# A graph-network block on one core: the end of the first pass and the output transfers rearranged

## The chip, the core and the metric

The kernel runs on one core of a Trainium2 chip. The core has five engines that run side by side and meet only through semaphores: TensorE (PE, matrix products into eight PSUM banks), VectorE (DVE), ScalarE (ACT), GpSimd (POOL) and SyncE (SP, which here only issues transfers). Sixteen DMA engines move data between the device memory and the on-chip memory. The metric is the device time of one launch in microseconds (us), the median of several runs.

## The reference

The input is `x` (3125 nodes, 256 features) and 50,000 edges, sorted by their target `dst`, each with a source and one of four types. Cut to what matters:

```python
xn  = layernorm(x)
# graph part: sums over the edges by target node and edge type
u   = xn @ root_w + gnn_b
for r in range(4):
    ssum = segment_sum(where(etype == r, (xn @ rel_w[r])[src], 0), dst)
    cnt  = segment_sum(etype == r, dst)
    u   += ssum / maximum(cnt, 1)
a   = sigmoid([u, xn] @ att_w.T + att_b)
gnn = tanh(u) * a + xn * (1 - a)
# mixing part: keys and values normalized per head, k^T v over all nodes, no softmax
q, k, v = split(xn @ w_qkv + b_qkv)
kv  = einsum(ln(k), ln(v)) / N
ret = einsum(q, kv) + xn
mix = gelu(ret @ w1 + b1) @ w2 + b2 + xn
x1  = x + gnn + mix
# feed-forward on the 1561 nodes with the largest routing weight, others pass through
xn2 = layernorm(x1);  w = xn2 @ wr + br
y   = (gelu_tanh(xn2 @ ffn_w1 + ffn_b1) @ ffn_w2 + ffn_b2) * w   # kept nodes only
out = x1 + xn2 + y
```

## The kernel before

The 3125 nodes are 25 tiles of 125 rows. One instruction stream per engine is written out by hand; nothing reorders it. What an engine has not yet reached in its own list cannot run, and each list stands at its first unfulfilled wait. The stages:

1. **First pass (0 to about 44 us).** x is loaded in eight chunks of tiles (`CHUNKS`), its row statistics are taken (`take_stats`, VectorE), it is normalized (ScalarE, five tiles on VectorE, `BY_DVE`), and each row is split into a high half-precision part (`high_parts`, ScalarE, L622) and the remainder, the low part (`low_parts`: VectorE at L848, GpSimd at L531 for tiles 8 to 22). The 512 half-precision values of a row are stored to `table` in device memory by SP (L407, two transfers per chunk, of partitions 0 to 111 and 112 to 124). The last two chunks are tiles 20 to 23 and tile 24. Beside it the keys and bases of the edge groups are prepared, and the bias of the mixing part is turned into rows (`take_bias` L881, `split_bias` L886 to L892, `take_bias_parts` L897 and L898 on VectorE, with TensorE products between them).
2. **Key pass (to about 131 us).** Per tile: TensorE turns it, ScalarE copies the turned tile (L681), TensorE makes keys and values (L1449, L1451), ScalarE squares them (L686), VectorE reduces and normalizes (L1004, L1019), TensorE sums k^T v (L1459). Between these, edge groups are added up: 256 edges each, whose 2 x 128 table rows GpSimd gathers by an indirect transfer (L541; it starts only when all of `table` is stored), VectorE makes a one-hot matrix (L959), TensorE multiplies (L1387, L1391) and VectorE adds the result to `acc` and `cnt` (L972, L974). There are 196 groups and 392 gathers, in one order from here to the end of the node pass; twelve slots hold gathered rows, and a gather waits until TensorE is done with its slot.
3. **A short serial stretch** (about 131 to 147 us) that forms the weights of the mixing part.
4. **Mixing pass** (to about 207 us), **node pass** (to about 553 us: relations, attention, second layernorm, feed-forward, 17 groups in every 3 tiles; tiles 10 and 18 have no feed-forward step) and the last feed-forward tiles with the selection (to about 590 us).
5. **Output.** For tiles 0 to 14 VectorE computes y times weight plus rest (L1352), for 15 to 24 ScalarE scales (L799) and GpSimd adds (L576). SP stores the result in the chunks of `FINAL_CHUNKS` (L475), again two transfers per chunk; it waits for the last tile of each chunk, in the order of the list, and at the end for all transfers.

`acc` holds eight planes of sums. The part of each plane that the first groups use (`0:LOW`, 1084 columns) must be zero before the first group's sum is added. GpSimd clears it with three memsets, planes 0 to 2, 3 and 4, and 5 to 7 (the last at L533), each raising `acc_cleared`; VectorE waits for three before its first one-hot. The other parts of the planes hold x and the table until ScalarE's helper `clear` (L586) zeroes them later.

Of the kernel before, what the change touches and what calls it, by code (L numbers as in the profile page):

```python
# [17 lines left out]
RELS = 4  # L18
# [27 lines left out]
LOW = CAP_NODE + NODES  # L46
# [4 lines left out]
BY_DVE = (18, 19, 22, 23, 24)  # L51
DVE_TILES = 15
PARTS = 65
FINAL_CHUNKS = ((0, 1), (15, 16), (1, 3), (16, 18), (3, 6), (18, 20), (6, 9), (20, 22), (9, 12), (22, 24), (12, 15), (24, 25))
SPREAD = ((0, 112), (112, 13))


# [54 lines left out]
def gps_block(nc, x, src, dst, etype, rel_w, root_w, gnn_b, att_w, att_b, w_qkv, b_qkv, kln_g, kln_b,  # L112
# [12 lines left out]
    with ExitStack() as ctx:  # L125
# [9 lines left out]
        planes = acc[:, :].rearrange("p (k n) -> p k n", n=NP)  # L135
# [345 lines left out]
        def _(pool):  # L481
# [47 lines left out]
            for i in POOL_LOW:  # L529
                pool.wait_ge(hi_done, i + 1)  # L530
                pool.tensor_tensor(tab(i)[:TOK, C:2 * C], xs(i)[:TOK], tab(i)[:TOK, 0:C], ALU.subtract)\  # L531
                    .then_inc(pool_lo_done, 1)
            pool.memset(planes[:, 5:2 * RELS, 0:LOW], 0.0).then_inc(acc_cleared, 1)  # L533


            pool.wait_ge(src_ready, 1)
            for c in range(len(CHUNKS)):
# [43 lines left out]
        def _(act):  # L581
# [91 lines left out]
            def kv_step(i):  # L673
# [9 lines left out]
                if s >= 0:  # L683
                    act.wait_ge(kv_done, i)
                    wait_past(act, var_done, i - 2)
                    act.activation(sq[:TOK, s % 2, :], bank[2 + s % 2][:TOK, :], ACT.Square).then_inc(squared, 1)  # L686
                    act.wait_ge(var_done, i)
                    act.activation(stats[:TOK, s % 2, 16:32], stats[:TOK, s % 2, 0:16], ACT.Sqrt, bias=eps_col[:TOK, :],
                                   scale=1.0 / HEADC).then_inc(kstd_done, 1)
                if i == 5:  # L690
                    act.wait_ge(wq_turned, 1)
                    act.activation(wqT.rearrange("p a n -> p (a n)"), bank[7][:, :], ACT.Copy).then_inc(wqt_ready, 1)
# [110 lines left out]
        def _(dve):  # L803
# [34 lines left out]
            def normalize(c):  # L838
                for i in range(*CHUNKS[c]):
                    if i in BY_DVE:  # L840
                        dve.wait_ge(rstd_done, c + 1)
                        dve.tensor_scalar(xs(i)[:TOK], xs(i)[:TOK], means_x[:TOK, i, 0:1], rstd[:TOK, i:i + 1],
                                          ALU.subtract, ALU.mult).then_inc(xn_by_dve, 1)
# [34 lines left out]
            def take_bias():  # L878

                dve.wait_ge(bias_turned, 1)  # L880
                dve.tensor_copy(bias_raw, bank[2][:, 0:6]).then_inc(bias_taken, 1)  # L881
# [36 lines left out]
            take_stats(7)  # L918
            invert_deviation(6)
            normalize(6)  # L920
            take_bias()
            invert_deviation(7)
            normalize(7)
            split_bias()
            low_parts(23, 25)
            take_keys()
            take_bias_parts()
            dve.tensor_scalar(grown[:TOK, :], xstd[:TOK, :], 2.0, None, ALU.add)
# [781 lines left out]
```

## Time and profile before

| | us |
|---|---|
| median of 3 runs (lowest to highest) | 610.29 (609.29 to 611.38) |
| the profiled execution, its own time | 609.06 |
| its span, first to last instruction | 607.3 |
| TensorE busy (matmuls) | 543.5 (89%) |
| VectorE busy | 472.2 (78%) |
| GpSimd busy | 416.8 (69%) |
| ScalarE busy | 253.2 (42%) |

All positions in the text are microseconds from the start of the span. The durations come from the profiled execution, which is 1.23 us below the median; 1.76 us of its time lie outside its span. GpSimd's share looks modest, but each of its gathers is followed by 0.30 us that the profile counts as idle.

### The profile page before, as it was taken

The numbers are of one execution on the slowest core, as the hardware profiler recorded it, in microseconds if no ns is written. First come the engines' busy times: TensorE is split into PE (matmuls) and PEld (weight loads), VectorE is DVE, ScalarE is ACT, GpSimd is POOL, SyncE is SP. The second block draws the span as 40 slices with busy tenths as digits, with TensorE's granted clock in tenths as the row PEclk, the third lists the DMA queues.
The fourth block names the chain that finished last, engine by engine and source line by source line (L and its number), as shares of the span: only waits on it lengthen the run. The fifth ranks groups of instructions, "written<-read, shape, count | busy, mean of one in ns | idle before, by whom it ended". The sixth has DMA issues, their size and how long they took to land.

```text
span 607.3 us, 14518 instructions
## 1 busy us (share of the span) xinstructions
PE 543.5 (89%) x4515; PEld 469.2 (77%) x4516; DVE 472.2 (78%) x1885; ACT 253.2 (42%) x689; POOL 416.8 (69%) x452
## 2 busy tenths in 40 slices
PE   3448999979999989999999899999997999999980
PEld 3435666658999878899899788999996899999870
DVE  5976988866576588877878887788888788887766
ACT  4833543325766424343343333333332334344331
POOL 8657777776777777777777777777777777760005
PEclk9658999987999989999999999999998999999995
DMA  9537679782555644444444444444444444440007
GB/s 239 166 110 198 185 201 265 212 275 87 158 154 166 188 131 131 130 130 128 132 129 132 129 138 129 141 134 131 137 131 131 132 131 131 131 129 20 2 3 209
DMA packets 58905, 87.11 MB, mean 143 GB/s; under 512 B 13502, under 2 KB 45773, under 8 KB 58830
## 3 DMA queue, kind: packets, MB, share of 16 engines
q0 software_dynamic: 18816, 51.41, 30.6%
q1 hardware_dynamic: 39067, 33.39, 18.7%
q10 hardware_dynamic: 946, 1.39, 0.8%
q8 instruction: 38, 0.62, 0.4%
q14 instruction: 38, 0.30, 0.2%
HBM read 70.14 MB, written 16.00 MB: 142 GB/s over the span
## 4 chain that ended last, share of the span: by engine, by line
PE 73%; DVE 14%; issue 4%; DMA 3%; ACT 2%; DVEq 2%; POOL 1%; SPq 1%; POOLq 0%
PE bank L1602 15%; PE bank L1615 13%; PE bank L1583 12%; PE bank L1387 9%; PE bank L1451 4%; PE bank L1525 3%; PE bank L1535 3%; PE bank L1573 3%; PE bank L1391 2%; PE bank L1365 2%; PE bank L1459 2%; DVE node_w L1352 2%; DMA acc<-in_x 1%; DMA rows<-table,src_t 1%; POOL rows L541 1%
## 5 line engine op out<-in xcount | busy, mean ns | idle before, releaser
L541 POOL DMA_INDIRECT rows<-table,src_t x392 | 377.7, 963 | 128.3 <-issue 100.9
L1387 PEld LDWEIGHTS bank<-onehot,rows 128*128 128x128 f16 x1568 | 86.9, 99 | 40.7 <-issue 32.4
L1387 PE MATMUL bank<-onehot,rows 128*128 128x96 f16 x1568 | 98.5, 207 | 16.0 <-issue 5.4
L972 DVE TENSOR_TENSOR acc<-bank,acc 128x192 f32 x196 | 69.1, 353 | 48.1 <-PE bank L1391 43.8
L1583 PE MATMUL bank<-node_w,acc 128*125 128x256 f32 x400 | 98.0, 389 | 0.0
L1602 PE MATMUL bank<-ctmp,node_w 128*128 128x125 f32 x800 | 95.7, 277 | 0.2
L1602 PEld LDWEIGHTS bank<-ctmp,node_w 128*128 128x128 f32 x800 | 91.4, 192 | 1.3 <-ACT ctmp L738 0.9
L1615 PE MATMUL bank<-node_w,work 128*125 128x256 f32 x400 | 90.9, 379 | 0.0
L959 DVE TENSOR_SCALAR onehot<-keyrow,key_t 128x96 f16<-128x96 f16 x392 | 83.0, 267 | 7.4 <-issue 1.8
L1583 PEld LDWEIGHTS bank<-node_w,acc 128*125 128x125 f32 x400 | 74.9, 192 | 11.0
L1615 PEld LDWEIGHTS bank<-node_w,work 128*125 128x125 f32 x400 | 72.9, 188 | 9.9
L746 ACT ACTIVATE work<-bank,fb 128x125 f32<-128x125 f32 x200 | 56.5, 368 | 24.4 <-PE bank L1602 24.2
L738 ACT ACTIVATE ctmp<-bank 128x250 f32<-128x250 f32 x25 | 9.5, 379 | 104.2 <-PE bank L1365 99.9
L1166 DVE SCALAR_TENSOR_TENSOR work<-bank,work 125x256 f32<-125x256 f32 x100 | 47.9, 479 | 2.2 <-PE bank L1583 0.4
L1391 PE MATMUL bank<-onehot,onesh 128*128 128x96 f16 x392 | 49.3, 208 | 0.0
L974 DVE TENSOR_TENSOR cnt<-bank,cnt 128x96 f32 x196 | 48.6, 248 | 0.1
L1451 PE MATMUL bank<-acc 128*125 128x512 f32 x100 | 48.5, 607 | 0.0
L781 ACT ACTIVATE count_rows<-cnt,small 1x125 f32<-1x125 uint16 x100 | 39.7, 397 | 17.9 <-DVE cnt L974 14.5
L576 POOL TENSOR_TENSOR node_w<-acc 125x256 f32<-125x256 f32 x10 | 8.7, 904 | 46.6 <-ACT acc L799 46.6
L1451 PEld LDWEIGHTS bank<-acc 128*125 128x125 f32 x100 | 19.6, 196 | 13.9 <-issue 13.0
L1573 PE MATMUL bank<-node_w,work 128*125 128x257 f32 x100 | 28.2, 407 | 0.0
L1004 DVE TENSOR_REDUCE stats<-acc 125x16 f32<-125x512 f32 x25 | 17.1, 684 | 14.0 <-ACT acc L686 13.1
(243 smaller groups left out, 783.3 us busy)
## 6 DMA issues: line engine op xcount, KB each, us to landing
rows<-table,src_t POOLq DMA_INDIRECT x392
xt_d<-acc SPq DMA_DIRECT2D x25, 125.0 KB
work<-xt_d SPq DMA_DIRECT2D x25, 125.0 KB
work<-xn_d SPq DMA_DIRECT2D x24, 128.0 KB
work<-base_d SPq DMA_DIRECT2D x24, 128.0 KB
xn_d<-acc SPq DMA_DIRECT2D x25, 112.0 KB
base_d<-work SPq DMA_DIRECT2D x25, 112.0 KB
acc<-in_x SPq DMA_DIRECT2D x5, 448.0 KB
```

Of the source, the lines that this page charges most:

```text
L541: return pool.indirect_dma_start(into, None, table, bass.IndirectOffsetOnAxis(ap=idx, axis=0))
L746: last = act.activation(hT[:, c, :], bank[4 + half][:, k * TOK:(k + 1) * TOK], ACT.Gelu_apprx_tanh, bias=fb1[:, c:c + 1])
L959: dve.tensor_scalar(onehot[:, span(slots[k], 1), :].rearrange("p o n -> p (o n)"), keyrow[:, :], key_t[:, k, span(g, 1)], None, ALU.is_equ ...
L972: dve.tensor_tensor(acc4[:, :, :, ds(col, NODES)], sums, acc4[:, :, :, ds(col, NODES)], ALU.add)
L974: return dve.tensor_tensor(cnt3[:, :, ds(col, NODES)], counts, cnt3[:, :, ds(col, NODES)], ALU.add)
L1166: node(dve.scalar_tensor_tensor(u[:TOK, 0:C], products(r), inverse[:, r:r + 1], u[:TOK, 0:C], ALU.mult, ALU.add), beside=column_of(t.back( ...
L1387: pe.matmul(bank[b][:, h * WIN:(h + 1) * WIN], rows_k[k][:, part * C + h * P:part * C + (h + 1) * P], hot_k[k], start=k == 0 and part == 0 ...
L1391: last = pe.matmul(bank[b][:, 2 * WIN:3 * WIN], onesh[:, :], hot_k[k], start=k == 0, stop=k == 1)
L1451: last = pe.matmul(bank[2 + s.b][:TOK, :], xts(i - 1)[:, h, :], wkv[:, h, :], start=False, stop=h == 1)
L1583: last = pe.matmul(products(r), acc4[:, h, r, t * TOK:(t + 1) * TOK], relw[:, h, r, :], start=h == 0, stop=h == 1)
L1602: last = pe.matmul(bank[4 + half][:, k * TOK:(k + 1) * TOK], w1[:, h, c * P:(c + 1) * P], xt3[f % TURNED][:, h, :], start=h == 0, stop=h == 1)
L1615: last = pe.matmul(y, hT[:, c, :], w2[:, c, :], start=False, stop=c == HCHUNKS - 1)
```

## The change

Four edits:

- `FINAL_CHUNKS`: seven chunks of 2, 2, 4, 4, 5, 4 and 4 tiles instead of twelve of 1 to 3 tiles.
- VectorE, first pass: `take_bias` goes behind the normalization of the last tile, and the last two low parts go ahead of `split_bias`.
- GpSimd's memset of planes 5 to 7 is removed.
- ScalarE clears them instead with its helper, in the key pass's first step, right behind the copy of the first turned tile.

```diff
-FINAL_CHUNKS = ((0, 1), (15, 16), (1, 3), (16, 18), (3, 6), (18, 20), (6, 9), (20, 22), (9, 12), (22, 24), (12, 15), (24, 25))
+FINAL_CHUNKS = ((0, 2), (15, 17), (2, 6), (17, 21), (6, 11), (21, 25), (11, 15))
...
-            pool.memset(planes[:, 5:2 * RELS, 0:LOW], 0.0).then_inc(acc_cleared, 1)
-
...
+                if i == 0:
+                    clear(planes[:, 5:2 * RELS, 0:LOW]).then_inc(acc_cleared, 1)
...
             invert_deviation(6)
             normalize(6)
-            take_bias()
             invert_deviation(7)
             normalize(7)
+            take_bias()
+            low_parts(23, 25)
             split_bias()
-            low_parts(23, 25)
             take_keys()
```

VectorE at the end of the first pass, as a piece of the difference: L842 normalizes, L881 is `take_bias`, L848 are the low parts, L886 and L887 begin `split_bias`.

```order
 L835 SCALAR_TENSOR_TENSOR shifts<-means_x,rstd 125x4
 L842 TENSOR_SCALAR acc<-acc,means_x,rstd 125x256 x2
-L881 COPY work<-bank 128x6
 L834 RECIPROCAL rstd<-work 125x1
 L835 SCALAR_TENSOR_TENSOR shifts<-means_x,rstd 125x1
 L842 TENSOR_SCALAR acc<-acc,means_x,rstd 125x256
+L881 COPY work<-bank 128x6
+L848 TENSOR_TENSOR acc<-acc 125x256 x2
 L886 COPY work<-bank 128x6
 L887 CAST work<-work 128x6
```

The two low parts now come before the seven operations of `split_bias` instead of behind them.

ScalarE where the first pass ends and the key pass begins, before: L622 are high parts, L681 copies turned tiles, L686 squares, L688 roots, L667 takes the queries' weights.

```order
L633 ACTIVATE base_row<-bank 1x196
L622 ACTIVATE acc<-acc 125x256
L681 ACTIVATE acc<-bank 128x250 x2
L686 ACTIVATE acc<-bank 125x512
L688 ACTIVATE stats<-stats,small 125x16
L667 ACTIVATE ctmp<-node_w 128x256 x2
```

The same place now (the lines of the kernel have moved up by two):

```order
L631 ACTIVATE base_row<-bank 1x196
L620 ACTIVATE acc<-acc 125x256
L679 ACTIVATE acc<-bank 128x250
L584 ACTIVATE acc<-small 128x3x1084
L679 ACTIVATE acc<-bank 128x250
L684 ACTIVATE acc<-bank 125x512
L686 ACTIVATE stats<-stats,small 125x16
L665 ACTIVATE ctmp<-node_w 128x256 x2
```

The clear of 3 x 1084 columns stands between the copies of the first and the second turned tile.

SP's last transfers before, from tile 12 on in the first of them:

```order
L475 DMA out<-node_w 112x2x256
L475 DMA out<-node_w 13x2x256
L475 DMA out<-node_w 112x3x256
L475 DMA out<-node_w 13x3x256
L475 DMA out<-node_w 112x256
L475 DMA out<-node_w 13x256
```

And now, the chunks from tile 17, tile 6, tile 21 and tile 11 on:

```order
L475 DMA out<-node_w 112x4x256
L475 DMA out<-node_w 13x4x256
L475 DMA out<-node_w 112x5x256
L475 DMA out<-node_w 13x5x256
L475 DMA out<-node_w 112x4x256
L475 DMA out<-node_w 13x4x256
L475 DMA out<-node_w 112x4x256
L475 DMA out<-node_w 13x4x256
```

The last 24 transfers became 14, and the last three chunks hold 13 of the 25 tiles.

## Rows read from the trace of the kernel before

**Rows 1.** Windows: us, busy us (count) by engine, TensorE's clock share, DMA share, GB/s.

```profile
60.00:131.00 71.00, 68.10 (x500) 44.22 (x499) 62.99 (x203) 29.08 (x68) 53.85 (x57) 1.00 0.79 219
```

**Rows 2.** Chain of waits, 20 to 56 us: start, us, what held the chain.

```profile
39.22 0.66 DVE acc L848 x2
...
41.62 1.82 DMA table<-acc
...
44.44 2.91 DMA rows<-table,src_t
```

**Rows 3.** Timeline of VectorE, first pass: start us, us, engine, line, operation.

```profile
21.57 2.64 DVE L848 TENSOR_TENSOR acc<-acc 125x256 f16<-125x256 f32 x3
...
34.07 0.72 DVE L842 TENSOR_SCALAR acc<-acc,means_x,rstd 125x256 f32<-125x256 f32 x1
...
35.38 3.34 DVE L888 CAST acc<-work 128x6 f32<-128x6 bf16 x1
...
39.05 0.17 DVE L892 TENSOR_TENSOR acc<-work 128x6 f32<-128x6 f32 x1
39.13 0.76 DVE L848 TENSOR_TENSOR acc<-acc 125x256 f16<-125x256 f32 x2
```

**Rows 4.** Timeline of GpSimd, end of the first pass.

```profile
31.37 4.57 POOL L531 TENSOR_TENSOR acc<-acc 125x256 f16<-125x256 f32 x7 [1.29 <-ACT acc L622]
35.89 2.81 POOL L533 MEMSET acc<- 128x3252 f32 x1
...
45.92 0.95 POOL L541 DMA_INDIRECT rows<-table,src_t  x1 [0.30 <-issue]
```

**Rows 5.** Timeline of SP's queue: the last four stores of the table.

```profile
39.57 2.44 SPq L407 DMA_DIRECT2D table<-acc  x4
```

**Rows 6.** Windows, the last stores' data moving (columns as in rows 1).

```profile
40.40:42.80 2.40, 2.19 (x8) 1.58 (x8) 1.45 (x7) 0.73 (x2) 0.00 (x0) 0.50 0.91 262
```

**Rows 7.** Timeline of ScalarE: start of the key pass, and a later clear.

```profile
41.33 0.73 ACT L681 ACTIVATE acc<-bank 128x250 f32<-128x250 f32 x2 [6.02 <-PE bank L1365]
44.63 0.60 ACT L686 ACTIVATE acc<-bank 125x512 f32<-125x512 f32 x1 [2.57 <-PE bank L1451]
...
141.69 3.30 ACT L586 ACTIVATE acc<-small 128x1552 f32<-128x1552 f32 x2
```

**Rows 8.** Timeline of TensorE: first groups of the key pass, a later one.

```profile
49.26 0.50 PE L1387 MATMUL bank<-onehot,rows 128*128 128x96 f16 x8 [2.51 <-issue]
...
54.02 0.50 PE L1387 MATMUL bank<-onehot,rows 128*128 128x96 f16 x8
...
57.11 0.50 PE L1387 MATMUL bank<-onehot,rows 128*128 128x96 f16 x8
...
95.70 0.50 PE L1387 MATMUL bank<-onehot,rows 128*128 128x96 f16 x8 [0.76 <-issue]
```

**Rows 9.** Windows, behind the first group (columns as in rows 1).

```profile
50.00:53.50 3.50, 3.50 (x10) 2.17 (x9) 1.35 (x4) 0.38 (x1) 2.66 (x3) 0.52 0.87 230
```

**Rows 10.** Timeline of GpSimd, last gather that waited for a slot.

```profile
147.14 0.94 POOL L541 DMA_INDIRECT rows<-table,src_t  x1 [2.49 <-PE bank L1391]
```

**Rows 11.** Timeline of TensorE, longest wait of the node pass.

```profile
463.17 0.80 PE L1387 MATMUL bank<-onehot,rows 128*128 128x96 f16 x8 [2.18 <-DMA rows<-table,src_t]
```

**Rows 12.** Costliest groups: busy us, mean ns, idle before.

```profile
L1602 PE MATMUL bank<-ctmp,node_w 128*128 128x125 f32 x800 | 95.7, 277 | 0.2
...
L1615 PE MATMUL bank<-node_w,work 128*125 128x256 f32 x400 | 90.9, 379 | 0.0
```

**Rows 13.** Timeline of the output: VectorE's last four tiles, SP's last transfer.

```profile
599.31 2.13 DVE L1352 SCALAR_TENSOR_TENSOR node_w<-acc,work 125x256 f32<-125x256 f32 x4
...
604.01 0.40 SPq L475 DMA_DIRECT2D out<-node_w  x1
```

**Rows 14.** Windows of the output's end (columns as in rows 1).

```profile
602.00:605.00 3.00, 0.00 (x0) 0.00 (x0) 0.00 (x0) 0.00 (x0) 0.00 (x0) 0.50 0.91 261
605.50:606.00 0.50, 0.00 (x0) 0.00 (x0) 0.00 (x0) 0.00 (x0) 0.00 (x0) 0.50 0.17 55
```

## The prediction

> **What bounds the kernel now.** I read the windows by stage first: from the key pass on TensorE is almost always busy, 68.10 of 71 us there [rows 1], so later stages give nothing and a gain must come from the two ends, where TensorE stands: the first 44 us and the output. The chain of waits says what the start hangs on: the last two low parts on VectorE, then SP's stores of the table, their landing, the first gather at 44.44, and from there the first group of the key pass [rows 2]. VectorE's timeline shows why the low parts are late: the normalization of tile 24 ends at 34.79, and then one small cast (L888, 128x6) takes 3.34 us, until GpSimd's memset of 2.81 us is over at 38.70 [rows 3, 4]. So the two removed things, the memset and `split_bias` ahead of the low parts, hold the same stretch of the path, and their costs must not be added.
>
> **Start of the gathers.** Now behind 34.79: `take_bias` (0.15 us), then the low part of tile 23, then of tile 24. Alone two take 0.76 us; beside GpSimd's own arithmetic three took 2.64, 0.88 each [rows 3]. GpSimd's low parts run until 35.94 [rows 4], so I take 0.7 for the first and 0.5 for the second: done at 36.15. The chunk of tiles 20 to 23 also needs GpSimd's tile 22, at 35.94, so its store starts at 36.1 instead of 39.57 [rows 5]. Behind it everything keeps its distance: data from 0.8 us later, 640 KB at 262 GB/s [rows 6], landing, first gather, landing of the second gather. So the gathers start 3.5 us earlier, at 40.9. Bounds: 3.6 (GpSimd's tile 22 is the limit) and 3.0 (both low parts at 0.88, and GpSimd's last one pushed back by one of them).
>
> The row of L888 shows one engine waiting for the whole instruction of the other. The Trainium skill, page "SBUF — State Buffer", section "SBUF: two separate sides", has this as a rule: VectorE and GpSimd share a port pair as an exclusive lock held for a full instruction. The trace agrees with its 3.34 us. The rule also speaks against this change, since the low parts (two inputs from the on-chip memory) now run against GpSimd's last low parts; by it each could wait for a whole one, 4.57/7 = 0.65 us, and the gain of this step would be 3.0 rather than 3.5.
>
> **Does TensorE follow?** Its first group at 49.26 waited 2.51 us for gathered rows; the second gather had started at 45.92, so rows are there 3.34 us later [rows 4, 8]. In the new kernel: 42.4 + 3.34 = 45.75. The other path is the key pass itself. `split_bias` begins at 36.15 instead of 34.72 and without the memset takes about 1.2 us; it ended at 39.22 [rows 3] and now ends at 37.35, 1.87 earlier. The copy of the first turned tile moves with it from 41.33 [rows 7] to 39.45 and ends at 39.8. Then the new clear: 3252 columns. Two clears of together 3616 columns took 3.30 us, 0.91 ns each [rows 7], so 3.0 us, until 42.8. Behind it in ScalarE's list stand the copy of tile 1 (0.37, to 43.15) and the squares of tile 0, at 43.2 instead of 44.63 [rows 7]: still earlier than before. VectorE's first one-hots wait for the clear until 42.8; behind them is only the reduction of those squares, so that wait costs nothing. TensorE's key products of tile 1 start at 43.15, take 1.8, and end at 44.95, ahead of the rows at 45.75. So the first group moves from 49.26 to 45.75: **-3.5 us**, with 0.8 us of cover for the clear. Were the clear 1 us slower, 0.2 us of it would show.
>
> **The clock behind it.** After its 2.51 us of waiting TensorE fell to the lower level (1.2 of 2.4 GHz) for 50 to 53.5 us, granted clock 0.52 [rows 9]. From the first group to the second it took 4.76 us, from the second to the third, same work at the full clock, 3.09 [rows 8]: 1.67 lost. Now the wait ahead of the first group is about 0.8 us. The wait of 0.76 us at 95.70 was followed by groups at full speed (0.50 for eight products) [rows 8]. I expect no fall here: **-1.5 us**, bounds 0 and -1.7.
>
> **Does it last to the end?** GpSimd issues a gather every 1.25 us with no gap and is nearly as full as TensorE: after the last wait for a slot, which ends at 147.14 [rows 10], it never stands, and in the node pass TensorE once waits 2.18 us for rows [rows 11]. So the later end goes by when that wait ends. It ends when TensorE has done its group behind the serial stretch, 2.49 us after GpSimd could have gone on; TensorE's shift of 5.0 is the gathers' 3.5 plus 1.5, which fits into the 2.49. All of it is passed on.
>
> **The output.** VectorE and GpSimd do the same as before; only SP's list changes. Before, SP issued without a pause at the end, last at 604.01 to 604.41, and the data ended at about 605.6 [rows 13, 14]. But the DMA engines were at 0.91 of their time at 261 GB/s [rows 14], so it is bytes, not issues, that ended last. Check: the chunk of tiles 9 to 11 was ready at 599.31 + 0.87 = 600.18, data from 0.9 later, nine tiles from there on at 128 KB: 1.152 MB at 261 GB/s is 4.4 us, 605.5. Now the chunk of tiles 6 to 10 waits for VectorE's eleventh tile, 599.31 [rows 13], data from 600.3, and it and the two chunks behind it are 13 tiles, 1.664 MB: 6.4 us, to 606.7. Fewer, larger transfers leave less between them; at full share, 261/0.91 = 287 GB/s, it is 5.8, to 606.1. I take 606.4: **+0.8 us**, with +1.1 and +0.5 for the two rates. The low bound is -2.0: SP's last issue would end near 602.4 instead of 604.41, and if the data kept their distance to it they would end at 603.6.
>
> That bound has a rule behind it. The Trainium skill, page "DMA: Bandwidth & Descriptors", section "Rules for kernel authors", says to coalesce small transfers into large ones. The 640 KB of the last table stores, mostly one transfer of the size of the new chunks, moved at 262 GB/s, as fast as the small output chunks; the rule finds no support in this trace.
>
> **The sum.** -3.5 - 1.5 + 0.8 = -4.2. The profiled execution of 609.06 would be 604.9. The median is 1.23 above it: 610.29 - 4.2 = 606.1.
>
> **Rivals.**
> - *The clock falls all the same* (0.8 us of waiting is enough so shortly after it rose): -3.5 + 0.8 = -2.7, **607.6**. For it: the clock was at the lower level right until the key pass. Against: the 0.76 us at 95.70 did nothing.
> - *Issues end the output, not bytes*: -5.0 - 2.0 = -7.0, **603.3**. For it: SP issued back to back from 601 on. Against: the DMA share of 0.91.
> - *The key pass hides the gathers' gain*: if the clear runs much slower than 0.91 ns a column, or the tile's chain over ScalarE and VectorE, not the rows, sets the pace, the first group follows only the bias, 1.9 us earlier, the clock stays as it was, and the output adds 0.8: -1.1, **609.2**.
> - *Slower*: a longer low clock in the node pass. TensorE now comes to the tile without feed-forward with another phase to the gathers and waits there again, more than the 2.18 us before 463.17. If the clock stays at the lower level from there into the next feed-forward step, its products (95.7 and 90.9 us for 25 tiles [rows 12], so 3.8 + 3.6 a tile) take twice as long: +7.4, so **613.5**. It decides if the low clock reaches into L1602. Against: before, the group behind that wait took 0.80 instead of 0.50, and that was made up before those products.
>
> **Chances.** Forecast 0.50, clock falls 0.19, issues 0.12, hidden gain 0.14, slower 0.05. A measurement here tells a change from none at about 0.3%, 1.8 us, so faster means below 608.5. Forecast, clock and issues are faster (0.81, of which 0.02 may miss the bound), of the hidden gain 0.02 too; the rest of it is no change, 0.14 with those 0.02; slower 0.05. Range: from 603.2, which takes in the issues' case, to 608.9, which takes in the fallen clock and some of the hidden gain.
>
> **What would show it.** Right: the L848 pair starts near 35 and ends near 36.2, the cast L888 takes under 0.3 us, the first gather starts at 40.9, the clear takes 3.0 us right behind the first tile's copy, the first group starts at 45.7, and the second is about 3.1 us behind it at full clock; the last gather held by a slot near 147 comes 5 us earlier; the output's data end 15.8 us behind VectorE's first output tile (15.0 before). Wrong: a first group later than 46.5, a granted clock below 0.9 between 46 and 52, a wait of GpSimd or TensorE in the node pass that was not there, or output data that end under 14.5 us behind that first tile.

## The result and the profile after

| | before | changed |
|---|---|---|
| median, 19 runs each (lowest to highest) | 607.24 us (604.54 to 611.38) | 603.10 us (600.02 to 606.39) |
| ratio changed / before, 95% interval | | 0.9924 (0.9904 to 0.9944) |
| profiled execution, its span | 609.06, 607.3 us | 606.39, 604.7 us |

The changed kernel is faster by 0.76% (0.56 to 0.96), 4.6 us. The forecast was -4.2 us and 606.1 with a range of 603.2 to 608.9. The difference was right and the absolute time was not: the median lies 0.1 us below the range, since before itself has a median of 607.24 over its 19 runs, not the 610.29 of the first three.

**The end of the first pass.** Timeline of VectorE and GpSimd in the changed kernel (start us, us, engine, line, operation, [idle before <- releaser]):

```profile
31.13 4.76 POOL L531 TENSOR_TENSOR acc<-acc 125x256 f16<-125x256 f32 x7 [1.29 <-ACT acc L620]
...
34.55 1.62 DVE L848 TENSOR_TENSOR acc<-acc 125x256 f16<-125x256 f32 x2
...
36.48 0.17 DVE L888 CAST acc<-work 128x6 f32<-128x6 bf16 x1
...
40.81 1.18 POOL L539 DMA_INDIRECT rows<-table,src_t  x1 [4.92 <-DMA table<-acc]
```

These answer to [rows 3, 4]. The low parts end at 36.17 (39.89 before), the cast takes 0.17 us instead of 3.34, and the first gather starts at 40.81 instead of 44.44.

**The key pass.** The clear on ScalarE and the first groups on TensorE, against [rows 7, 8]:

```profile
39.59 2.90 ACT L584 ACTIVATE acc<-small 128x3252 f32<-128x3252 f32 x1
```

```profile
45.51 0.50 PE L1387 MATMUL bank<-onehot,rows 128*128 128x96 f16 x8
...
48.98 0.50 PE L1387 MATMUL bank<-onehot,rows 128*128 128x96 f16 x8
52.07 0.50 PE L1387 MATMUL bank<-onehot,rows 128*128 128x96 f16 x8
...
56.81 0.50 PE L1387 MATMUL bank<-onehot,rows 128*128 128x96 f16 x8 [0.58 <-issue]
...
67.99 0.50 PE L1387 MATMUL bank<-onehot,rows 128*128 128x96 f16 x8 [1.28 <-issue]
...
93.19 0.50 PE L1387 MATMUL bank<-onehot,rows 128*128 128x96 f16 x8 [1.93 <-issue]
```

The first group is 3.75 us earlier than before, the second 5.04, the third 5.04. Counting the groups from 0, groups 4, 8 and 17 now wait, and behind the last of them the clock falls. Windows from 50 to 100 us (columns as in rows 1):

```profile
50.00:60.00 10.00, 9.42 (x67) 6.03 (x66) 9.25 (x32) 3.61 (x9) 7.79 (x8) 1.00 0.80 212
60.00:90.00 30.00, 28.56 (x211) 19.02 (x209) 26.55 (x84) 14.92 (x33) 22.76 (x24) 1.00 0.74 203
90.00:100.00 10.00, 8.07 (x55) 5.20 (x55) 5.45 (x18) 2.37 (x6) 7.56 (x9) 0.83 0.89 282
```

The clock column (behind the five engines) says 1.00 until 90 and 0.83 after that. TensorE's lead over before is 5.0 us at group 1, 3.3 at group 8 (67.99 against 71.28), 2.5 at group 17 (93.19 against 95.70) and 0.9 at group 29, the last ahead of the serial stretch (125.03 against 125.89). The view calls what ended the waits at groups 4, 8 and 17 "issue", but TensorE's list waits there for the rows' semaphore, and the last landing event of the rows is 0.1 us ahead of the group each time (at 67.90 for group 8, at 93.10 for group 17). So these are waits for gathered rows.

**The gathers.** GpSimd's waits for a slot at the serial stretch, and its last gather, which started at 543.74 before:

```profile
135.03 0.94 POOL L539 DMA_INDIRECT rows<-table,src_t  x1 [2.75 <-PE bank L1391]
...
140.67 0.94 POOL L539 DMA_INDIRECT rows<-table,src_t  x1 [0.96 <-PE bank L1391]
...
144.64 0.94 POOL L539 DMA_INDIRECT rows<-table,src_t  x1 [1.49 <-PE bank L1391]
...
541.17 0.94 POOL L539 DMA_INDIRECT rows<-table,src_t  x1 [0.30 <-issue]
```

Before, the last such wait ended at 147.14 [rows 10]. So it comes 2.50 us earlier, not 5.0, and the last gather 2.57. From the 0.9 us of group 29 the lead grew to 2.5 again in the serial stretch: there the clock is at its lower level from 131.7 to 142.0, before from 131.9 to 145.5.

This trace is of one execution, the slowest of the 19. Three runs below (e4, e7, e8) have the same code up to the output, and the last such wait ends there at 145.19, 141.80 and 142.06.

**The output.** VectorE, GpSimd and SP's transfers, windows, and what SP waited for at its very end, against [rows 13, 14]:

```profile
587.91 10.76 DVE L1352 SCALAR_TENSOR_TENSOR node_w<-acc,work 125x256 f32<-125x256 f32 x15 [0.16 <-DVE work L1347]
```

```profile
600.00:603.00 3.00, 0.00 (x0) 0.00 (x0) 0.00 (x0) 0.00 (x0) 0.00 (x0) 0.50 0.98 301
603.00:604.00 1.00, 0.00 (x0) 0.00 (x0) 0.00 (x0) 0.00 (x0) 0.00 (x0) 0.50 0.17 57
```

```profile
SPq L125 <- DMA out<-node_w: 3.0, 1, 3.0
```

The data moved at 301 GB/s instead of 261, and nearly all of it had by 603.2, 15.3 us behind VectorE's first tile (15.0 before). The last packets of the trace end 16.0 us behind that tile (15.5 before). From the tile to the end of the span it is 16.7 us in both.

### The profile page after: what moved, and what is told of

The parts are those of the page before. It is cut to its first block, busy times and chain, and to the rows that moved or that the text cites. A ratio compares the mean times of both kernels' runs of the same rounds, so it can differ in the third digit from the quotient of the medians.

```text
span 604.7 us, 14508 instructions
## 1 busy us (share of the span) xinstructions
PE 542.1 (90%) x4515; PEld 467.7 (77%) x4516; DVE 470.0 (78%) x1885; ACT 255.7 (42%) x690; POOL 414.3 (69%) x451
## 4 chain that ended last, share of the span: by engine, by line
PE 76%; DVE 14%; issue 3%; DMA 2%; ACT 2%; DVEq 1%; SPq 0%; POOL 0%; ACTq 0%
PE bank L1602 15%; PE bank L1615 13%; PE bank L1583 12%; PE bank L1387 9%; PE bank L1451 6%; PE bank L1525 3%; PE bank L1535 3%; PE bank L1573 3%; PE bank L1365 2%; PE bank L1391 2%; PE bank L1459 2%; DVE node_w L1352 2%; DMA acc<-in_x 1%; DVE work L1166 1%; DVE onehot L959 1%
## 5 line engine op out<-in xcount | busy, mean ns | idle before, releaser
L972 DVE TENSOR_TENSOR acc<-bank,acc 128x192 f32 x196 | 69.2, 353 | 46.8 <-PE bank L1391 45.2
L1583 PE MATMUL bank<-node_w,acc 128*125 128x256 f32 x400 | 97.7, 388 | 0.0
L1391 PEld LDWEIGHTS bank<-onehot,onesh 128*128 128x128 f16 x392 | 27.9, 99 | 0.0
L684 ACT ACTIVATE acc<-bank 125x512 f32<-125x512 f32 x25 | 14.9, 596 | 30.1 <-PE bank L1451 30.1
```

Of the source, the lines that this page charges most:

```text
L972: dve.tensor_tensor(acc4[:, :, :, ds(col, NODES)], sums, acc4[:, :, :, ds(col, NODES)], ALU.add)
L1391: last = pe.matmul(bank[b][:, 2 * WIN:3 * WIN], onesh[:, :], hot_k[k], start=k == 0, stop=k == 1)
L1583: last = pe.matmul(products(r), acc4[:, h, r, t * TOK:(t + 1) * TOK], relw[:, h, r, :], start=h == 0, stop=h == 1)
```

## The experiments

Every ratio is to the kernel before in the same session. The medians of before in them were 606.45 (e1 to e4), 607.75 (e5 to e8), 606.91 (e9 to e12), 605.68 (e13, e14) and 606.92 us (e15, e16). "Gather" is the start of the first gather, "groups" lists TensorE's waits over 0.5 us for gathered rows in the key pass by group (from 0), both from the one profiled execution. The ratio stands for 6 to 19 executions, the other columns for one: e4, e7 and e8 have the changed kernel's code up to the output, e3 that of before, and their rows show how much one execution differs from the next.

| run | ratio (95%) | gather | first group | groups that wait, us |
|---|---|---|---|---|
| before | 1 | 44.44 | 49.26 | 0: 2.51; 17: 0.76 |
| changed | 0.9924 (0.9904 to 0.9944) | 40.81 | 45.51 | 4: 0.58; 8: 1.28; 17: 1.93 |
| e1_low_only | 0.9918 (0.989 to 0.9946) | 40.34 | 47.13 | none |
| e2_clear_only | 0.9953 (0.9931 to 0.9976) | 41.55 | 45.78 | 0: 0.96; 1: 1.53; 17: 2.13 |
| e3_chunks_only | 1.0005 (0.9985 to 1.0024) | 44.18 | 48.49 | 0: 1.72; 2: 1.31 |
| e4_after_again | 0.9923 (0.9897 to 0.9949) | 40.88 | 45.54 | 8: 1.75; 17: 2.32 |
| e5_late_loads | 0.9903 (0.988 to 0.9926) | 40.90 | 45.50 | 4: 1.19; 17: 1.04 |
| e6_before_late | 0.9952 (0.9932 to 0.9973) | 44.20 | 48.47 | 0: 1.34; 2: 1.68 |
| e7_old_chunks | 0.9918 (0.9894 to 0.9942) | 40.81 | 45.63 | 8: 1.99 |
| e8_ten_chunks | 0.992 (0.9897 to 0.9944) | 40.47 | 44.76 | 1: 0.65; 8: 1.78; 17: 1.13 |
| e9_clear_twice | 0.9924 (0.9894 to 0.9954) | 40.89 | 49.65 | none |
| e10_gathers_late | 0.9967 (0.9944 to 0.999) | 41.83 | 46.11 | 0: 1.46; 1: 2.16 |
| e11_no_xn_stores | 0.9912 (0.9884 to 0.994) | 40.37 | 44.60 | 1: 0.66; 8: 1.32; 17: 1.32 |
| e12_low_late | 0.9911 (0.9881 to 0.994) | 40.28 | 47.68 | none |
| e13_small_early | 0.9996 (0.9967 to 1.0025) | 44.13 | 49.05 | 0: 3.35; 17: 1.01 |
| e14_low_late_small_early | 0.9968 (0.9942 to 0.9993) | 44.11 | 48.51 | 0: 1.35; 2: 0.51; 17: 0.68 |
| e15_small_in_pauses | 0.9917 (0.9893 to 0.9941) | 40.82 | 45.73 | 2: 0.80; 17: 0.72 |
| e16_pauses_and_late_loads | 0.9903 (0.9876 to 0.993) | 40.82 | 45.99 | none |

### Each part alone

e1 is the kernel before with the VectorE reordering alone, e2 with the clear on ScalarE alone, e3 with the seven chunks alone, e4 the changed kernel again.

```diff
 e1, against before
-            take_bias()
             invert_deviation(7)
             normalize(7)
+            take_bias()
+            low_parts(23, 25)
             split_bias()
-            low_parts(23, 25)
 e2, against before
-            pool.memset(planes[:, 5:2 * RELS, 0:LOW], 0.0).then_inc(acc_cleared, 1)
+                if i == 0:
+                    clear(planes[:, 5:2 * RELS, 0:LOW]).then_inc(acc_cleared, 1)
 e3, against before
+FINAL_CHUNKS = ((0, 2), (15, 17), (2, 6), (17, 21), (6, 11), (21, 25), (11, 15))
```

> The kernel before with the two low parts ahead of the bias's split as the only edit; the memset stays on GpSimd. Theory (the memset and the order hold the same stretch): low parts end near 36.2, first gather near 40.9, as in the changed kernel, because the memset ends at 38.7 and the table has not landed by then. But the bias's split is held to 38.7 by the memset, so the key pass starts as before (key products near 41.9), and the first group comes at 46.5: -2.8 us. Whole time -2 to -3.5 us. Rival (the memset is what costs): the first gather stays above 43, the time within 1 us of before.

> The kernel before with the memset moved to ScalarE as the only edit. Theory: L888 takes under 0.5 us, the split ends near 36.3, the low parts near 37.0, the first gather near 41.8 (-2.6 us), the first group near 46.6 (-2.6 us). Whole time -2 to -3.5 us. With e1 this shows that the two edits share one stretch: their sum would be -5.4 at the first group and both together gave -3.75. Rival (they add up): one of the two gives under 1.2 us at the first group.

> The kernel before with the seven output chunks as the only edit. Bytes theory: from VectorE's first output tile to the end of the span 16.6 us before; here 16.7 to 17.4, time 0 to +0.8 us. Issue theory: 14.6 us, time -2 us.

> The changed kernel, unaltered, for a second trace. In the first one TensorE was 5.0 us ahead of before at the second group, lost 1.3 us at 68 us and 1.2 us at 93 us waiting ahead of a group, and then 1.7 us to a fallen clock. If the waits are for gathered rows (the gathers are only 3.5 us ahead), they stand here at the same groups, and only their length and the clock's fall behind them vary. Rival: they are stray stalls of the instruction supply and stand elsewhere or nowhere. Time -4.6 us against before, as the 19 runs say.

Measured: 0.9918, 0.9953, 1.0005 and 0.9923. The reordering alone gives the whole gain (-5.0 us, 95% -6.7 to -3.3). In it the memset is still there, as VectorE's and GpSimd's timelines of e1 show, but no small cast stands in front of the low parts any more:

```profile
34.06 1.62 DVE L848 TENSOR_TENSOR acc<-acc 125x256 f16<-125x256 f32 x2
35.35 2.81 POOL L533 MEMSET acc<- 128x3252 f32 x1
...
35.79 2.39 DVE L887 CAST work<-work 128x6 bf16<-128x6 f32 x1
38.22 0.17 DVE L888 CAST acc<-work 128x6 f32<-128x6 bf16 x1
...
47.13 0.50 PE L1387 MATMUL bank<-onehot,rows 128*128 128x96 f16 x8
```

What waits for the memset is `split_bias` (its cast L887 takes 2.39 us, until the memset is over), and through it TensorE's first group, 1.6 us later than in the changed kernel. No cost of that can be told: e1 measured no less than the changed kernel. e1 was expected at -2 to -3.5 us and gained more. e2 alone gives 2.9 us by its own way to an earlier first gather, and nothing on top of e1: the two edits hold the same stretch, and their gains don't add. The chunks give nothing that can be told from zero.

The second trace of the changed kernel, e4, has the long waits of the first at groups 8 and 17, and the clock falls behind the latter again (0.83 from 90 to 100 us).

### Waits in the key pass: the late loads and the chunks

e5 is the changed kernel, e6 the kernel before, with two 512 KB loads of relations' weights moved behind the key pass; e7 is the changed kernel with the old twelve chunks, e8 with ten that keep small ones at the end.

```diff
 e5 and e6
-                      (relw[:, 0, :, 0:C], rel_w[:, 0:P, :].rearrange("r p n -> p r n")),
-                      (relw[:, 1, :, 0:C], rel_w[:, P:C, :].rearrange("r p n -> p r n")),
...
             sp.dma_start(w2, ffn_w2.rearrange("(c p) n -> p c n", p=P)).then_inc(ffn_w_in, 16)
+            for a in range(2):
+                sp.dma_start(relw[:, a, :, 0:C], rel_w[:, a * P:(a + 1) * P, :].rearrange("r p n -> p r n")).then_inc(ffn_w_in, 16)
 e7
+FINAL_CHUNKS = ((0, 1), (15, 16), (1, 3), ..., (12, 15), (24, 25))
 e8
+FINAL_CHUNKS = ((0, 2), (15, 17), (2, 5), (17, 20), (5, 8), (20, 23), (8, 11), (23, 25), (11, 13), (13, 15))
```

> The changed kernel with the two loads of the relation weights (512 KB each, issued by SP in the middle of the key pass, near 84 us) moved behind the key pass, where the feed-forward weights are loaded. Theory: in both traces of the changed kernel TensorE waits 1.9 to 2.3 us at the group behind these loads (group 17) because the gathered rows share the DMA engines with them, and the clock falls behind the wait (1.7 us). Here no wait over 0.5 us at group 17 and a granted clock of 1.00 from 90 to 100 us; 2 to 4 us less than the changed kernel at group 18, of which the serial stretch behind the key pass, where GpSimd is held anyway, passes on 1 to 3; against before -5.5 to -8 us. Rival (the wait is a stray stall of the instruction supply at that place of the program): wait and time as in the changed kernel, -4.6.

> The same move of the two loads in the kernel before. There the wait at group 17 was 0.76 us and the clock stayed up. Theory: wait gone, -0.5 to -1.5 us. With e5 it tells whether the loads cost the changed kernel more than the kernel before, that is, whether they took part of the gain. Rival: no effect beyond 0.3 us, or the same effect in both.

> The changed kernel with the twelve output chunks of before. From VectorE's first output tile to the end of the span: 16.6 us as before, against 16.8 and 17.2 in the two traces of the changed kernel. Time as the changed kernel's or up to 0.5 us less: -4.6 to -5.1 us against before.

> The changed kernel with ten output chunks of 2, 2, 3, 3, 3, 3, 3, 2, 2 and 2 tiles. By the bytes reckoning what counts is how many tiles are left when VectorE's eleventh is done: here chunk (8, 11), then 2 + 2 + 2, so 9 tiles instead of 13. From VectorE's first output tile to the end: 15.8 to 16.3 us, so 0.5 to 1 us less than the changed kernel. If completion and not bytes sets the end, 16.6 as with the others.

Measured: 0.9903, 0.9952, 0.9918, 0.992. The later loads gain 2.9 us on the kernel before (0.5 to 1.5 were expected), resolved, though the first gather stays where it was (44.20). On the changed kernel they gain perhaps 1.2 us more than the change alone, which the intervals don't resolve; the wait at group 17 shrank to 1.04 us, not under the 0.5 that was expected, and the clock stayed up. The two chunk lists differ from the changed kernel by nothing, and the time from VectorE's first output tile to the end of the span was 16.7 us in e3, e7 and e8. The 0.5 to 1 us that e8 should have gained didn't come. In e4 it was 17.2, as SP's last row of waits there has it: 

```profile
SPq L125 <- DMA out<-node_w: 3.6, 1, 3.6
```

With twelve chunks that last wait is 2.2 us in before and 2.4 in e7. The larger transfers are issued sooner and land later.

e7 and e8 show something else. Up to the output they are the changed kernel, yet at group 17 TensorE waits 0.32 and 1.13 us instead of 1.93 and 2.32 (the changed kernel's trace and e4), and the clock doesn't fall. e7's windows, TensorE's timeline and GpSimd's:

```profile
90.00:100.00 10.00, 9.68 (x78) 1.00 0.97 295
```

```profile
92.06 0.50 PE L1387 MATMUL bank<-onehot,rows 128*128 128x96 f16 x8 [0.32 <-issue]
...
95.14 0.50 PE L1387 MATMUL bank<-onehot,rows 128*128 128x96 f16 x8
```

```profile
141.80 0.94 POOL L539 DMA_INDIRECT rows<-table,src_t  x1 [1.15 <-PE bank L1391]
```

From group 17 to the next it is 3.08 us here and 4.77 in the changed kernel's trace (93.19 to 97.96). The last wait for a slot ends about 3 us earlier, and the two profiled executions took 601.32 and 602.20 us instead of 606.39 and 605.32.

### TensorE's first group against the first gather

e9 does the clear on ScalarE twice, one after the other, which holds back the one-hots and the first group but no gather. e10 puts nine small linked memsets ahead of the first gather, which holds back gathers alone. e11 leaves out the key pass's stores of the normalized rows, and the node pass loads rows of x in their place, so its output is another.

```diff
 e9
+                    link(clear(planes[:, 5:2 * RELS, 0:LOW]))
 e10
+        spare = sb("spare", [P, 40], f32)
...
+            for k in range(9):
+                link(pool.memset(spare[:, :], float(k)))
 e11
-                store_rows(xn_d, i, xs(i), rows_stored)
...
-                load_rows(n_xn, t, xn_d)
+                load_rows(n_xn, t, x)
```

> The changed kernel with ScalarE's clear done twice, 2.9 us more ahead of the first squares; nothing else. Theory (the gathers' start sets the pace of the key pass, and what TensorE gains on them it waits off at groups 4, 8 or 17): first gather at 40.9 as before, first group about 2.2 us later than in the changed kernel, near 47.8, but group 17 starts where it does in the others (91 to 93.5 us), without a wait over 1 us ahead of it, and the time is the changed kernel's within 1 us: -3.6 to -5.6 us against before. Rival (TensorE's first group is passed on, as my forecast had it): group 17 2 us later than the changed kernel's, time -2 to -2.6.

> The changed kernel with nine small linked memsets on GpSimd between the landing of the table and the first gather, about 1.8 us. Theory: every gather of the key pass starts 1.8 us later, and so do the groups from 8 on; time 1 to 2 us above the changed kernel, -2.6 to -3.6 us against before. Rival: the first group moves by that, but the rest is caught up; time as in the changed kernel.

> The changed kernel without the stores of the normalized rows in the key pass (125 KB a tile, two transfers); the node pass loads rows of x in their place, so the output differs and only the time is read. Theory (the waits at groups 4, 8 and 17 are for gathered rows that share the DMA engines with SP's transfers): none of these waits over 0.5 us, group 17 near 89 to 90 us, and 1 to 3 us less at group 29 than in the changed kernel. Rival (the waits come from the gathers' own pace of 2.5 us a group, or from something else than data): the waits stand as they are.

> The candidate for the best: the kernel before with only the low parts moved ahead and the two loads of the relation weights behind the key pass; memset on GpSimd and twelve output chunks as before. The first alone gave -5.0 us, the second alone -2.9; if the loads only cost when TensorE is ahead of the rows, together -5 to -6.5; if they add up, -7 to -8.

Measured: 0.9924, 0.9967, 0.9912, 0.9911. The timeline and windows of e9:

```profile
39.59 5.85 ACT L584 ACTIVATE acc<-small 128x3252 f32<-128x3252 f32 x2
45.64 0.71 DVE L960 TENSOR_SCALAR onehot<-keyrow,key_t 128x96 f16<-128x96 f16 x4 [5.97 <-ACT acc L584]
...
49.65 0.85 PE L1388 MATMUL bank<-onehot,rows 128*128 128x96 f16 x8
...
53.88 0.50 PE L1388 MATMUL bank<-onehot,rows 128*128 128x96 f16 x8
```

```profile
44.00:50.00 6.00, 4.24 (x10) 1.89 (x11) 2.25 (x7) 3.48 (x8) 4.48 (x6) 0.60 0.41 102
50.00:60.00 10.00, 10.00 (x65) 7.19 (x63) 7.82 (x26) 3.62 (x9) 7.70 (x8) 0.90 0.86 235
```

The first group is at 49.65, later than in before, and the clock is low as it was there; still the median keeps its whole gain. In the trace TensorE never waits for rows in the key pass, and of the 4.1 us that its first group lost to the changed kernel 1.4 are left at group 17 (94.59, later than the 91 to 93.5 that was expected; e7 and e8 are there at 92.06 and 92.16). Against e7, 2.5 of 4.0 us are left. So a third to two thirds of a lead at the first groups is waited away by group 17. It isn't proof that TensorE's time is worth nothing: the profiled execution of e9 took 605.21 us, the slowest of its six, and its lead over before at the last slot (143.84 against 147.14) stems for the most part from the serial stretch, where the clock was at its lower level for 6.8 us instead of 13.6.

e10 keeps TensorE's first group near (46.11), delays the gathers (41.83 against 40.81, while its first pass ran 0.5 us earlier), and loses 2.6 us of the gain. That is more than the delay. Its trace has waits of 1.46 and 2.16 us at groups 0 and 1 and a clock at its lower level from 51.7 to 55.1, so what the late gathers cost by themselves and what the clock's fall behind them cost is not separated. e12 is the kernel before with e1's reordering and the later loads; it changes neither the memset nor the chunks, and its 0.9911 is no different from the changed kernel's.

e11 asks what makes rows late at groups 8 and 17: without those stores the DMA share from 60 to 70 us is 0.52 instead of 0.73, and the wait at group 8 is the same, in one trace. Windows of TensorE of the changed kernel and of e11 (us, busy, clock, DMA share, GB/s), and e11's timeline:

```profile
60.00:70.00 10.00, 8.72 (x72) 1.00 0.73 198
```

```profile
60.00:70.00 10.00, 8.68 (x61) 1.00 0.52 138
```

```profile
67.16 0.50 PE L1386 MATMUL bank<-onehot,rows 128*128 128x96 f16 x8 [1.32 <-issue]
```

So the bytes of these stores aren't what holds group 8. They aren't without effect: gathers 10 to 19 land 3.3 us after their start on average here, against 3.8 to 4.2 in the four traces of the changed kernel's code.

### What makes the rows late

SP's list in the key pass also holds 27 transfers that write single 4-byte elements into columns of `small`. e13 (the changed kernel) and e14 (e12) issue 26 of them in the first pass: eight ahead of the table's stores, four, seven and seven behind its third, fourth and fifth chunk. e15 and e16 issue 18, in SP's pauses; e16 has the later loads as well.

```diff
 e15 (18 of the transfers; the rest stays where it was)
+            tiny = [loads[k] for k in (*range(2, 19), 31)]
+            def load_tiny(n):
+                for _ in range(n):
+                    to, ap = tiny.pop(0)
+                    sp.dma_start(to, ap, allow_slow_non_contiguous=True).then_inc(small_in, 16)
...
                     sp.dma_start(table[lo * TOK:hi * TOK, :]...).then_inc(table_stored[c], 16)
+                load_tiny({0: 10, 3: 3, 4: 5}.get(c, 0))
```

> The changed kernel; 26 of SP's transfers in the key pass, those that write single columns of `small` from 4-byte elements, are issued in the first pass, between the table's stores. The first gather should stay at 40.9 (if the last table stores aren't pushed back). Theory A (these transfers, of single elements, hold the DMA queues on which the gathered rows land): the waits of TensorE at groups 8 (1.3 to 1.8 us) and 17 (1.9 to 2.3 us) are gone or under 0.5, the clock stays at 1.00 from 90 to 100 us, and the ratio to before falls from 0.9923 to about 0.990. Theory B (something else, such as gathers' own transfers or the loads of the weights, makes them late): the waits at groups 8 and 17 stand at 1 us or more in the profile, and the ratio stays at 0.9915 to 0.993. Theory C (the time goes by the first gather alone, whatever TensorE waits for in the key pass): the waits may go, but the ratio stays at 0.992.

> The kernel before, with the low parts ahead of the bias's operations and the two large loads of the relations' weights behind the key pass (0.9911 alone), and now also the 26 small transfers in the first pass. First gather expected at 40.3. Theory A: there were no waits at the groups in that kernel, so little is to be had in the key pass: 0.990 to 0.991; theory B and C: 0.991. If it is the small transfers that slow the gathers, the distance from a gather's start to its rows' use falls everywhere, and 0.989 would be possible.

> The changed kernel; 18 of the small transfers (all but the queries' bias columns) issued in SP's pauses of the first pass: ten behind the table's first chunk, three and five behind its fourth and fifth. First gather expected at 40.9 to 41.2. Theory A (the small transfers make gathered rows late): the waits at groups 8 and 17, 1.3 to 1.8 and 1.9 to 2.3 us, fall under 0.5. Theory B (something else): they stand at 1 us or more. On the ratio both say 0.9925 as long as the first gather stays, 0.991 if waits and clock count for something.

> The same, and the two 512 KB loads of the relations' weights behind the key pass (0.9903 without the other edit, with a wait of 1.19 us at group 4 and of 1.04 at group 17). Theory A: no wait over 0.5 us at any group, clock at 1.00 throughout from 44 to 125 us; ratio 0.990. Theory B: waits of about 1 us at some groups all the same, ratio 0.990. If the ratio goes by the first gather alone: 0.992.

Measured: 0.9996, 0.9968, 0.9917, 0.9903. In e13 and e14 the seven transfers ahead of the sixth chunk pushed SP's last table stores back; its timeline in e13:

```profile
33.35 3.18 SPq L430 DMA_DIRECT2D small<-in_L_mix_b_qkv  x6
36.58 0.43 SPq L430 DMA_DIRECT2D small<-in_L_gnn_att_weight  x1
37.10 4.09 SPq L439 DMA_DIRECT2D table<-acc  x6
```

and the first gather is at 44.13. Everything else of the change is in e13, and its gain is nil (-2.0 to +1.5 us). The first gather was expected at 40.9 and 40.3, so neither run is the test that it was meant to be. e13 shows instead that without the earlier first gather the rest of the change gives nothing that can be told; its first group (49.05) and its early fall of the clock are as in before, too. e15 keeps the gather at 40.82. The wait at group 8 is gone, that at group 17 is 0.72, and one of 0.80 stands at group 2; with the later loads as well (e16) there is none in the whole key pass. Timeline of TensorE in e15 at group 8:

```profile
66.91 0.50 PE L1398 MATMUL bank<-onehot,rows 128*128 128x96 f16 x8
...
67.33 0.50 PE L1398 MATMUL bank<-onehot,rows 128*128 128x96 f16 x8
```

For the large loads the traces agree: by the landing events of the rows' semaphores, gathers 31 to 40 land 4.4 to 4.7 us after their start on average in the five runs that move the loads (e5, e6, e12, e14, e16), and 5.1 to 5.9 in the other thirteen. For the transfers of single elements theory A is likely and not shown. The second gather of group 8 lands 2.9 us after its start in e15 and e16, and 5.0 to 5.4 in the changed kernel, e4, e7 and e8; but gathers 10 to 19 take as long on average in e15 as there (3.95), and e5, which moves no small transfer, has no wait at group 8 either. All of that is worth 0 to 1.3 us against the changed kernel, which the intervals don't tell from nothing.

## Why the prediction was right and wrong

**The path to the end.** GpSimd starts a gather about every 1.25 us from the first of 392 to the last. It waits for a slot at one to three gathers only, all between 130 and 148 us, and never after (other gathers now and then take 0.1 to 0.3 us longer). From the start of gather 78, which ends the last such wait, to the last gather it is 394.6 to 396.7 us in all 18 traces, and VectorE's first output tile comes 45.5 to 47.2 us behind that. So a profiled execution takes its last slot wait's end plus 459.0 to 461.9 us, and what is gained must be gained before it:

| | first gather | group 17 | lower clock between 44 and 125 us | last slot wait ends | profiled execution, us |
|---|---|---|---|---|---|
| before | 44.44 | 95.70 | 49.9 to 53.4 | 147.14 | 609.06 |
| e3 (same code up to the output) | 44.18 | 94.59 | none | 144.78 | 604.53 |
| changed | 40.81 | 93.19 | 94.2 to 97.6 | 144.64 | 606.39 |
| e4 (the same) | 40.88 | 93.74 | 94.3 to 97.7 | 145.19 | 605.32 |
| e7 (same code up to the output) | 40.81 | 92.06 | none | 141.80 | 601.32 |
| e8 (same code up to the output) | 40.47 | 92.16 | none | 142.06 | 602.20 |
| e1 | 40.34 | 91.31 | none | 142.04 | 601.68 |
| e9 | 40.89 | 94.59 | 45.2 to 52.0 | 143.84 | 605.21 |
| e13 | 44.13 | 95.71 | 49.9 to 53.3 | 147.12 | 606.67 |
| e15 | 40.82 | 91.71 | none | 141.55 | 600.53 |

Two things are in it. The last slot is released by TensorE (group 33), and TensorE gets there by the rows up to about group 17 and by its own work behind that: from group 17 to group 29 its rows lie ready ever longer. A lead at the first groups is therefore waited away in part, and a wait with a fall of the clock at group 17 is not made up: it is about 3 us between e7 or e8 and the changed kernel's own trace. And one trace is one execution: a kernel's executions spread over 2 to 7 us, about as much as the change gives.

Step by step:

- **Start of the gathers, -3.5.** Right: -3.63 in the trace. Both low parts took 1.62 us, more than the 1.2 taken, but began 0.4 earlier: the last normalization ended at 34.55, and `take_bias` lay beside it. The port rule cited there (the Trainium skill, "SBUF — State Buffer", "SBUF: two separate sides") would have made it 3.0; the extra 0.86 us (1.62 against 0.76 for two) is near one whole low part of GpSimd (4.76/7 = 0.68), and it was within the bounds. e1, which has this start and keeps the memset, measured -5.0 (-6.7 to -3.3), and the changed kernel -4.6. How much of that is this start and how much a clock that stays up is not separated.
- **The first group follows, with cover for the clear.** The positions were right (45.51 against 45.75; clear 2.90 against 3.0). Their worth was not: e9 moved the first group back to 49.65, and its median lost nothing (0.9924, within 0.3%).
- **The clock, -1.5.** Right in this pair of traces: the granted clock from 50 to 60 us is 1.00 and the second group gained 5.04. But the fall of [rows 9] isn't in every trace of that code. e3 and e6, whose first gather is where before had it, have no fall behind their first groups, and e3's last slot wait ends 2.36 us earlier than before's. So a part of the -1.5 was no property of the kernel before. And a new fall came: TensorE ran ahead of the rows, waited at groups 4, 8 and 17, and behind group 17 it went to the lower clock in two traces of four.
- **"All of it is passed on."** This step failed. It looked for waits at the first group and from 147 us on, and put those in between at nothing without a reason. The trace has 3.8 us of waits for rows at groups 4, 8 and 17 and 1.7 of a low clock behind the last, and of the lead of 5.04 at the second group 2.50 arrive at the last slot (1.95 in e4). In e7 and e8, without the fall, 5.34 and 5.08 arrive, against the same trace of before. Whether all of it comes through changes from trace to trace of the same code.
- **The output, +0.8.** Too large by the traces: the last packets came 0.5 us later behind the first tile, the end of the span 0.1, and 0.5 in e4. e3 measured +0.3 (-0.9 to +1.5), which rules out neither 0 nor 0.8. 261 GB/s was no ceiling, as the chunks of 4 and 5 tiles moved at 301; bytes ended last, but faster. Of the coalescing rule (the Trainium skill, "DMA: Bandwidth & Descriptors", "Rules for kernel authors") I had said that the trace gives it no support. It does now, for the rate; the end did not come earlier, since the last wait for landing grew from 2.2 to 3.0 us. The low bound's -2.0 is refuted by e3.
- **"610.29 - 4.2 = 606.1."** This step failed too, and it put the time outside the range. It rested on three executions of before, all above 609; the median of 19 is 607.24, and in the later sessions it is 605.68 to 607.75. The measured ratio on 610.29 would give 605.7. The range took in the bounds of the costs but nothing for the level, and the profiled 609.06 beside it was no second witness, since the executions of one kernel spread over 2 to 7 us.

That the sum came out near the measured difference is in part luck: the two terms beside the start, -1.5 and +0.8, are not resolved by any run, and the waits in the key pass were not in it. Of the rivals, the issues' case named 603.3, near the median, by a mechanism that e3 refutes. "The key pass hides the gathers' gain" and "slower" didn't happen: at the tile without feed-forward TensorE waits as before, at 460.64 for 1.79 us against 2.18 [rows 11]:

```profile
460.64 0.80 PE L1387 MATMUL bank<-onehot,rows 128*128 128x96 f16 x8 [1.79 <-DMA rows<-table,src_t]
```

**Which version is best.** e5, e16 and e12 measured 0.9903, 0.9903 and 0.9911. None is resolved from the changed kernel; e12 does it with a small edit, two low parts and two loads moved.

**Left open.** Why the later loads gain 2.9 us in the kernel before (e6): in its one trace the last slot wait ends at 145.27, and in e3, which keeps the loads, at 144.78. How often the clock falls in the key pass and in the serial stretch of each kernel, since every run has one trace; e7 and e8 also ran on another chip than e4, so a difference of chips isn't excluded. And how a transfer of single elements would delay the rows.

## What to carry to other kernels

When one engine feeds another through a ring of slots, find the last place where the feeder waits for a free slot. From there on its list alone, count times spacing, gives the end, and what is gained must reach that place. A lead of the fed engine ahead of it lasts only as far as the feeder's items are there: follow it through the next waits, and count a fall of the clock behind a new, longer wait as a term. Before a term is taken from one trace, ask whether another execution of the same code shows it. Forecast the difference, and give the absolute level a width of its own when only three runs of the kernel before are known.

## What the runs showed of the hardware

- A transfer of a few hundred bytes still takes SP about 0.5 us (six in 3.18 us, e13), and with 18 of them moved out of a stretch with gathers there was no wait at group 8 (e15, e16), where four traces of the changed code have one of 1.3 to 2.0 us. Cutting the DMA share there by 0.21 (e11) left it. That the small transfers caused it is not shown.
- TensorE waited 1.93 and 2.32 us at group 17 in two traces of one code, and the clock fell behind it; in the two others it waited 0.32 and 1.13 us, and the clock stayed up. The last slot was released 2.6 to 3.4 us earlier there.
- With two 512 KB loads out of their way, gathers 31 to 40, of 128 rows each, land 4.4 to 4.7 us after their start on average instead of 5.1 to 5.9.
- Output chunks of 4 and 5 tiles (transfers of 448 and 560 KB, with 52 and 65 KB beside them) moved at 301 GB/s, those of 1 to 3 tiles at 261, but the end came no earlier.
- Nine linked 128x40 memsets on GpSimd took 1.64 us, 0.18 us each.
